# Graph attention and quantised feed-forward in one kernel: the transposes from TensorE to DMA, the row normalisation into PSUM, a rounding by int16 conversion

## Chip, cores and metric

The kernel runs on one core of one Trainium2 chip. The metric is the device time of one execution in microseconds (us): the median of several runs. A second number, the span, is the time from the first to the last instruction in the profiled execution.

## The reference

64 graphs of 128 nodes with 384 features. Each row is normalised, then goes through a masked attention over the graph's adjacency, and then through a feed-forward layer with 8-bit weights.

```python
def gnn(x, adj, W1, b1, W2, b2, W3, b3, W4, b4):      # x is layernorm(x)
    mask0, mask1 = adj == 0, adj == 1
    q, k = x @ W1.T + b1, x @ W2.T + b2
    att = einsum('bnd,bmd->bnm', q, k) / 28.0
    dia = softmax(where(mask0, -1e9, att))
    prior = softmax(where(mask0, -1e9, 2.0 * adj + 4.0 * adj))
    fusion = softmax(where(mask0, -1e9, dia * prior))
    g_x1 = einsum('bnm,bmd->bnd', fusion, x) @ W3.T + b3
    no_self = softmax(where(mask1, -1e9, att))
    return g_x1 + einsum('bnm,bmd->bnd', no_self, g_x1) @ W4.T + b4
def ffn(x, weight_t, bias):                           # x is layernorm(x)
    x_int8 = clip(round(x / 0.02), -128, 127)
    return (x_int8 @ weight_t) * 0.0002 + bias
x = x + gnn(layernorm(x), adj, ...)
return x + ffn(layernorm(x), weight_t, bias)
```

## The kernel before

Every engine has a list written out by hand; semaphores alone tie the lists together. The work goes in 16 groups of G = 4 graphs, one group per step. A pass over one group is longer than a step: step t treats group t in its first stage (products with the weights, scores), group t - 1 in its second (softmaxes, output products, x1, the first residual sum) and group t - 2 in its third (quantise, product with the 8-bit weights wq, store). The steps 0 to 3 and 14 are written out, the others stand in a loop of two; step 15 and what follows it is `finish`.

Weights are folded beforehand, in `prep`: W1 and W2 to one matrix a (so that the scores are x a x), W3 and W4 W3 to yw. To keep precision, each f32 operand is split in a high f16 part (ScalarE writes `..._hi`) and a low part (VectorE subtracts and writes `..._lo`), and each product is three f16 matmuls per block of 128 features.

TensorE in a steady step, in order: eight y units (`y_unit`, nine matmuls of 384 or 385 columns each, x against yw) in a ring of four PSUM banks; the three q units (`q_unit`, x against a, 512 columns) around the rest: q 0, then four z units (`z_unit`, quantised rows against wq), the transposes `p_t` of the second softmax P (f32, 4) and `f_t` of the fusion softmax F (f16 high and low part, 8), q 1, the product `pf_t` of F and P, q 2, the transposes `transposes_x` of the next group's normalised rows (f32, 12), the four output units (`o_units`, 24 matmuls of 384 columns) and last the `scores` (36 matmuls of 128 columns). A transpose is a matmul against `ident` (lines 496, 556, 564); all other products are recorded at line 490.

What the others do for these transposes: GpSimd normalises the rows of the next group (`normalise`, L1388, f32 into xn in SBUF). Behind the transposes ScalarE copies PSUM to xt_hi (L798, three of 512), the transposed F (L845, one of 1024) and pt_hi (L840), and VectorE makes xt_lo (L1093) and pt_lo (L1191). GpSimd also adds the summed bias b34 to x, into a tile xb (`x_bias`, L1434); `x1_rows` on VectorE (L1075) adds it to the output product.

The quantiser: ScalarE scales and shifts x1 into v2 in f32 (`norm50`, L827, four per step), VectorE clips it (L1147), and rounds it by adding and subtracting 1.5 x 2^23 (L1153) into bf16 xq. SyncE then transposes xq to xqt by one DMA (L383), 12 tiles of 128 x 128.

Loads and stores go through SyncE's queue, in order: transpose of xq, store of group t - 2, load of x (L344) and adj (L350) two steps ahead. x_t has two slots. After every scores product VectorE first does `row_terms` and masks (`masked_scores`, lines 1100 to 1126), a chain of seven dependent instructions, before its other work.

Of the kernel before, what the change touches and what calls it, by code (L numbers as in the profile page):

```python
# [49 lines left out]
MAGIC = 1.5 * 2.0**23  # L50
XS = 16.0
PS = 4096.0
# [5 lines left out]
class Step:  # L58
# [4 lines left out]
    def __init__(self, eng, value, peeled):  # L63
        self.value = value
        self.peeled = peeled
        self.plus = {k: max(0, value + k) if peeled else value + k for k in (-2, -1, 0, 1, 2)}
        if not peeled:
            for k in self.plus:
                eng.compute_val(self.plus[k])
# [8 lines left out]
def build(nc, x, adj, W1, b1, W2, b2, W3, b3, W4, b4, Wq, bias, out):  # L78
# [5 lines left out]
    assert P == 128 and D % P == 0 and B % (2 * G) == 0 and D < 512  # L84

    with ExitStack() as ctx:
# [14 lines left out]
        q_bank = [ps[:, i, :] for i in (2, 1, 3)]  # L101

        pt_bank = [ps[:, i, :] for i in (3, 0)]
        ft_bank = [ps[:, i, :].bitcast(F16) for i in (0, 2)]
        gt_bank = [ps[:, i, :] for i in (2, 1)]
        xt_bank = [ps[:, i, :] for i in (0, 1, 2)]
# [26 lines left out]
        ident16 = sb("ident16", [P, P], F16)  # L133
# [18 lines left out]
        x_t = sb("x_t", [P, 2, G, D])  # L152
# [7 lines left out]
        xn = sb("xn", [P, G, D])  # L160
        xb = sb("xb", [P, 2, G, D])
# [26 lines left out]
        pn = sb("pn", [P, G, P])  # L188
        f_hl = sb("f_hl", [P, 2, G, P], F16)
        ft_hl = sb("ft_hl", [P, 2, G, P], F16)  # L190
        pt_hi = sb("pt_hi", [P, G * P], F16)
        pt_lo = sb("pt_lo", [P, G * P], F16)
# [10 lines left out]
        xq = sb("xq", [P, G, D], BF16)  # L203
        xqt = sb("xqt", [P, G, C, P], BF16)
# [4 lines left out]
        v2 = flat_w[:, 2 * G * D:3 * G * D].rearrange("p (g d) -> p g d", g=G)  # L209
# [10 lines left out]
        ident_cast = sem("ident_cast")  # L220
# [12 lines left out]
        v_ready = sem("v_ready")  # L233
        scales_ready = sem("scales_ready")
# [4 lines left out]
        x_loaded = sems("x_loaded", 2)  # L239
# [7 lines left out]
        xt_ps = sems("xt_ps", C)  # L247
        xt_hi_done = sems("xt_hi_done", C)
        xt_lo_done = sems("xt_lo_done", C)
# [28 lines left out]
        pt_ps = sem("pt_ps")  # L278
        ft_ps = sem("ft_ps")
        pt_hi_done = sem("pt_hi_done")  # L280
        pt_lo_done = sem("pt_lo_done")
        ft_done = sem("ft_done")
# [11 lines left out]
        vc_done = sem("vc_done")  # L294
# [10 lines left out]
        def steps(eng, step):  # L305
# [5 lines left out]
            for t in range(4):  # L311
                step(Step(eng, t, True), t % 2, t >= 1, t >= 2)
            with eng.Fori(0, (NG - 6) // 2) as i:
                for half in (0, 1):
# [1185 lines left out]
```

## Time and profile before

| | us |
|---|---|
| median of 3 runs | 516.99 (516.92 to 518.06) |
| the profiled execution's own time | 519.07 |
| its span | 516.6 |
| TensorE, matmul, busy | 488.2 (95%) |
| VectorE busy | 462.1 (89%) |
| ScalarE busy | 333.1 (64%) |
| GpSimd busy | 305.9 (59%) |
| granted TensorE clock, mean | 0.981 |
| DMA, queue q1, of 16 engines | 26.2% |

The span is what the profile's rows divide; the profiled execution's own time has 2.5 us around it. Shares of busy time are means over the whole span; a matmul's duration in a row overlaps with the next one, since they are pipelined, so that the start of one to the start of the next tells its cost.

### The profile page before, as it was taken

Reading aid. Unit: us, or ns where it says so; the run is one execution under the profiler, and the core shown is the slowest. Engines: PE = TensorE matmul, PEld = TensorE weight load, DVE = VectorE, ACT = ScalarE, POOL = GpSimd, SP = SyncE. Lnnn points to the kernel's source line nnn. Section 1 sums busy time; section 2 is a strip of 40 time slices with the busy share of each in tenths; the row PEclk is TensorE's granted clock in tenths of the full one; section 3 lists DMA queues with packets and bytes.
Section 4 is the critical chain, followed back from the end, with each engine's and each line's share of the span. In section 5 each row is a group of like instructions: output and inputs, shape, how many; then the busy total and the mean of one; then the engine's idle time right before and its main releaser. Section 6 shows DMA issues by size and latency. Waiting matters only on the chain.

```text
span 516.6 us, 10322 instructions
## 1 busy us (share of the span) xinstructions
PE 488.2 (95%) x3382; PEld 302.7 (59%) x3382; DVE 462.1 (89%) x1154; ACT 333.1 (64%) x855; POOL 305.9 (59%) x426
## 2 busy tenths in 40 slices
PE   6998999999999999999999999999999999998673
PEld 4555556565656566565656565665656565665341
DVE  2777889999999999999999999999999999987865
ACT  3535876758585877757584868767584858766531
POOL 0305276756666776756666666767666667764534
PEclk9999999999999999999999999999999999999876
DMA  8400203221414123122314132132214141110035
GB/s 266 137 2 1 82 2 99 76 83 37 139 30 143 34 78 96 61 81 67 106 30 142 30 114 58 61 92 80 81 30 142 30 142 31 63 32 1 0 92 153
DMA packets 53054, 39.09 MB, mean 76 GB/s; under 512 B 26522, under 2 KB 53027, under 8 KB 53027
## 3 DMA queue, kind: packets, MB, share of 16 engines
q1 hardware_dynamic: 53008, 38.75, 26.2%
q8 instruction: 13, 0.21, 0.2%
q14 instruction: 15, 0.11, 0.1%
q10 hardware_dynamic: 18, 0.00, 0.0%
HBM read 19.88 MB, written 12.58 MB: 63 GB/s over the span
## 4 chain that ended last, share of the span: by engine, by line
DVE 33%; ACT 25%; PE 15%; POOL 9%; issue 7%; DMA 1%; POOLq 0%; DVEq 0%; SPq 0%; ACTq 0%
PE ps L490 11%; ACT ex L780 9%; ACT w_in L827 6%; DVE x L1075 5%; DVE w_in L1069 5%; DVE st L1080 5%; ACT y_hi L775 5%; PE ps L496 4%; DVE q_lo L1086 4%; DVE f L1177 3%; ACT fexp L814 3%; POOL fn L1425 3%; POOL rs L1370 3%; ACT f_hl L836 2%; DVE f_hl L1186 2%
## 5 line engine op out<-in xcount | busy, mean ns | idle before, releaser
L490 PE MATMUL ps<-yw_hi,xt_hi 128*128 128x384 f16 (+1 forms) x384 | 125.2, 326 | 1.2 <-DVE xt_lo L1093 1.2
L490 PE MATMUL ps<-yw_hi,xt_lo 128*128 128x384 f16 (+1 forms) x384 | 124.9, 325 | 0.0
L490 PE MATMUL ps<-yw_lo,xt_hi 128*128 128x384 f16 (+1 forms) x384 | 124.9, 325 | 0.0
L775 ACT ACTIVATE y_hi<-ps 128x384 f16<-128x384 f32 (+1 forms) x128 | 57.2, 482 | 76.7 <-PE ps L490 76.6
L780 ACT ACTIVATE ex<-masked,ebias,k_att 128x128 f32<-128x128 f32 x192 | 92.1, 486 | 2.4 <-DVE ebias L1126 2.4
L1367 POOL TENSOR_SCALAR ve<-mv 128x4 f32<-128x4 f32 (+1 forms) x33 | 14.2, 430 | 118.6 <-DVE mv L1204 71.5
L1402 POOL TENSOR_TENSOR w_in<-x,brow 128x384 f32<-128x384 f32 x64 | 73.1, 1174 | 0.1
L1063 DVE TENSOR_TENSOR y_lo<-ps,y_hi 128x384 f16<-128x384 f32 (+1 forms) x128 | 68.5, 546 | 2.1 <-ACT y_hi L775 1.8
L1434 POOL TENSOR_TENSOR xb<-x_t,b 128x384 f32<-128x384 f32 x64 | 62.7, 1011 | 0.0
L490 PE MATMUL ps<-xt_lo,a_hi 128*128 128x512 f16 x144 | 54.6, 379 | 0.0
L490 PE MATMUL ps<-xt_hi,a_lo 128*128 128x512 f16 x144 | 54.6, 379 | 0.0
L490 PE MATMUL ps<-xt_hi,a_hi 128*128 128x512 f16 x144 | 54.6, 379 | 0.0
L490 PEld LDWEIGHTS ps<-yw_hi,xt_hi 128*128 128x128 f16 x384 | 37.2, 97 | 26.7 <-ACT c L724 1.8
L490 PEld LDWEIGHTS ps<-yw_hi,xt_lo 128*128 128x128 f16 x384 | 37.2, 97 | 25.4
L490 PEld LDWEIGHTS ps<-yw_lo,xt_hi 128*128 128x128 f16 x384 | 37.4, 97 | 24.0
L1388 POOL TENSOR_SCALAR xn<-x_t,rs,nm 128x384 f32<-128x384 f32 x64 | 48.9, 777 | 2.7 <-POOL nm L1375 2.7
L827 ACT ACTIVATE w_in<-x,nm,rs 128x384 f32<-128x384 f32 x64 | 40.2, 696 | 14.2 <-POOL nm L1375 14.2
L805 ACT ACTIVATE q_hi<-ps,c_s 128x512 f16<-128x512 f32 x48 | 32.7, 682 | 25.7 <-PE ps L490 25.7
L490 PE MATMUL ps<-wq,xqt 128*128 128x384 bf16 x192 | 37.1, 344 | 8.4 <-DMA xqt<-xq 8.4
L490 PE MATMUL ps<-y_hi,ft_hl 128*128 128x384 f16 x128 | 42.6, 338 | 1.5 <-issue 1.5
L1411 POOL TENSOR_TENSOR u<-ex 128x128 f32<-128x128 f32 x64 | 27.3, 458 | 26.3 <-ACT ex L780 26.3
L1075 DVE SCALAR_TENSOR_TENSOR x<-ps,k_out,xb 128x384 f32<-128x384 f32 x64 | 37.1, 600 | 0.8 <-PE ps L490 0.8
(140 smaller groups left out, 1159.2 us busy)
## 6 DMA issues: line engine op xcount, KB each, us to landing
x_t<-x SPq DMA_DIRECT2D x16, 768.0 KB, 4.6
out<-w_in SPq DMA_DIRECT2D x15, 768.0 KB, 3.6
adj_t<-adj SPq DMA_DIRECT2D x16, 256.0 KB, 4.8
w_in<-L_gnn_W SPq DMA_DIRECT2D x6, 192.0 KB, 3.7
w_in<-L_gnn_W SPq DMA_DIRECT2D x2, 576.0 KB, 9.5
out<-w_in SPq DMA_DIRECT2D x4, 192.0 KB, 2.9
brow<-L_gnn_b SPq DMA_DIRECT2D x2, 192.0 KB, 6.7
xqt<-xq SPq DMA_TRANSPOSE x17, 3.7
```

The lines of the kernel that those rows point to most:

```text
L490: mm = pe.matmul(acc, st, mv, start=(opens and n == 0), stop=(closes and n == len(pairs) - 1))
L775: nc.scalar.activation(y_hi[:, half, i, lo:hi], ring_w[n % 4][:, 0:hi - lo], ACT.Copy).then_inc(y_hi_done[n], 1)
L780: ins = nc.scalar.activation(ex[:, kind, i], masked[:, kind, i], ACT.Exp, bias=ebias[:, kind, i:i + 1], scale=k_att[:], accum_out=esum[:, ...
L805: nc.scalar.activation(q_hi[:, j, :], q_bank[j], ACT.Identity, bias=c_s[:, j:j + 1]).then_inc(q_hi_done[j], 1)
L827: ins = nc.scalar.activation(v2[:, i], x1[:, half, i], ACT.Identity, bias=nm2[:, i:i + 1], scale=rs2[:, i:i + 1])
L1063: nc.vector.tensor_tensor(y_lo[:, half, i, lo:hi], ring_w[n % 4][:, 0:hi - lo], y_hi[:, half, i, lo:hi], ALU.subtract).then_inc(y_lo_done[ ...
L1069: nc.vector.scalar_tensor_tensor(o_t[:, half, n], ring_w[n][:, 0:D], EFF_SCALE, o_t[:, half, n], ALU.mult, ALU.add).then_inc(out_done[n], 1)
L1075: nc.vector.scalar_tensor_tensor(x1[:, 1 - half, n], ring_w[n][:, 0:D], k_out[:], xb[:, 1 - half, n], ALU.mult, ALU.add).then_inc(x1_done[ ...
L1388: ins = nc.gpsimd.tensor_scalar(xn[:, i], x_t[:, (half + ahead) % 2, i], rs1[:, i:i + 1], nm1[:, i:i + 1], ALU.mult, ALU.add)
L1402: ins = nc.gpsimd.tensor_tensor(o_t[:, half, i], x1[:, half, i], brow[:, 2, :], ALU.add)
L1411: ins = nc.gpsimd.tensor_tensor(u[:, i], ex[:, DIA, i], ex[:, PRIOR, i], ALU.mult)
L1434: ins = nc.gpsimd.tensor_tensor(xb[:, half, i], x_t[:, half, i], b34[:], ALU.add)
```

## The change

Four things at once.

1. **No transpose on TensorE behind `prep`.** ScalarE normalises the rows (`x_norm`) from x_t into PSUM banks 0 to 2, two groups ahead, copies them rounded to f16 and with the order of blocks changed into xh (`x_high`); VectorE subtracts and writes xl (`x_low`). Two DMA transposes bring xh and xl to xt_hi and xt_lo. P is split before it is transposed (`p_high`, `p_low`), and P and F go through a DMA transpose of 8 tiles each. For groups 0 and 1 x_norm writes into ex in SBUF.
2. **int16.** norm50 writes v2 as int16, and one instruction clips it into bf16 xq. xq and xqt lie over y32.
3. **Step 0 in eight banks**, in the order of units 0, 2, 4, 6, 1, 3, 5, 7; some scalars and the bias sum move behind the first units.
4. **Bias into x_t.** x_t has four slots, x is loaded three groups ahead, GpSimd adds b34 in place. GpSimd also takes five small instructions from VectorE: `sums_product`, two of `prior_terms`, two of `row_terms`.

The lists are reordered around it: scores stand ahead of the output units on TensorE, ScalarE begins a step with the exponentials, and the dependent small instructions of VectorE stand between the x1 rows. The loop is now over four steps; step 15 is a full step.

```diff
+            def normalised_t(t, half, made, src, dst, into):
+
+                sp.wait_ge(ident_ready, 1)
+                sp.wait_ge(made, t + 2)
+                sp.wait_ge(s_ps, t + 0)
+                sp.dma_start_transpose(dst[:, 1 - half].rearrange("p c (g m) -> p (c g) m", g=G),
+                                       src[:].rearrange("p c g m -> p (c g m)")).then_inc(into, 16)
...
+            def f_t(t):
+
+                sp.wait_ge(ident_ready, 1)
+                sp.wait_ge(f_lo_done, t + 0)
+                sp.wait_ge(o_ps[G - 1], t - 1)
+                sp.dma_start_transpose(ft_hl[:].rearrange("p h g m -> p (h g) m"),
+                                       f_hl[:].rearrange("p h g m -> p (h g m)")).then_inc(ft_in, 16)
...
-            def step(t, half, b, c):
-                ys_and_q0(t, half, b, c)
+            def step(t, quarter, b, c):
+                half = quarter % 2
+                if is_first(t):
+                    first_ys(t, half)
+                else:
+                    ys(t, half, b, c)
+                if within(t, 1) and not is_first(t):
+                    pe.wait_ge(xl_done, t + 2)
+                for j in range(C):
+                    if is_first(t):
+                        pe.wait_ge(y_lo_done[FIRST[j]], 1)
+                    q_unit(half, j)
...
                 if b:
-                    pe.wait_ge(scores_read, t + 0)
-                    p_t(t)
-                    f_t(t)
-                q_unit(half, 1)
-                if b:
                     pe.wait_ge(q_lo_done[0], t + 1)
                     pf_t(t)
-                pe.wait_ge(pt_lo_done, t + 0)
-                q_unit(half, 2)
-                transposes_x(t, b)
+                    pe.wait_ge(scores_read, t + 0)
+                scores(t, half)
                 if b:
                     o_units(t, half, c)
-                scores(t, half)
...
+            def x_norm(t, ahead):
+
+                act.wait_ge(nm1_done, t + (ahead + 1))
+                act.wait_ge(xl_done, t + ahead)
+                if ahead == 2:
+                    act.wait_ge(gt_lo_done, t + 0)
+                    for j in range(C):
+                        act.wait_ge(q_lo_done[j], t + 1)
+                for i in range(G):
+                    ins = nc.scalar.activation(xn_of(t, ahead)[:, i], x_t[:, x_slot(t, ahead), i], ACT.Identity,
+                                               bias=nm1[:, i:i + 1], scale=rs1[:, i:i + 1])
+                ins.then_inc(xn_done, 1)
...
-                nc.vector.tensor_scalar(xq[:, lo:hi], v2[:, lo:hi], MAGIC, -MAGIC, ALU.add, ALU.add
+                nc.vector.tensor_scalar(xq[:, lo:hi], v2[:, lo:hi], 127.0, -128.0, ALU.min, ALU.max
                                         ).then_inc(xq_done, 1)
...
+            def x_bias(t, quarter, ahead):
+
+                pool.wait_ge(xn_done, t + (ahead + 1))
                 for i in range(G):
-                    ins = nc.gpsimd.tensor_tensor(xb[:, half, i], x_t[:, half, i], b34[:], ALU.add)
+                    row = x_t[:, (quarter + ahead) % 4, i]
+                    ins = nc.gpsimd.tensor_tensor(row, row, b34[:], ALU.add)
                 ins.then_inc(xb_done, 1)
```

In `finish` the order is now, on TensorE: pf_t of the last group, its output units, all eight z units; on SyncE: the transposes of P, F and xq of group 14, the store of group 14, then the last transposes of xq in two halves and the four stores of group 15.

The order on SyncE in a steady step (x_t and adj_t are the loads, out the store; y names the tile over which xq and xqt now lie). Before:

```order
L383 DMA_TRANSPOSE xqt<-xq 128x12x128
L394 ISA
L394 DMA out<-w_in 128x4x384
L344 ISA
L344 DMA x_t<-x 128x4x384
L350 ISA
L350 DMA adj_t<-adj 128x4x128
```

Now:

```order
L407 DMA_TRANSPOSE xt_hi<-xh 128x12x128
L407 DMA_TRANSPOSE xt_lo<-xl 128x12x128
L416 DMA_TRANSPOSE y<-y 128x12x128
L424 DMA_TRANSPOSE pt_hl<-p_hl 128x8x128
L432 DMA_TRANSPOSE ft_hl<-f_hl 128x8x128
L451 ISA
L451 DMA out<-w_in 128x4x384
L377 ISA
L377 DMA adj_t<-adj 128x4x128
L371 ISA
L371 DMA x_t<-x 128x4x384
```

Four transposes join the one; the load of x is last.

The order on VectorE at the end of a step, from the second product's low part to the last row statistics (x stands for x1, w_in for the output tile). Before:

```order
L1196 SCALAR_TENSOR_TENSOR gt_lo<-ps,gt_hi 128x512
L1086 SCALAR_TENSOR_TENSOR q_lo<-ps,c_s,q_hi 128x512
L1093 TENSOR_TENSOR xt_lo<-ps,xt_hi 128x512 x3
L1075 SCALAR_TENSOR_TENSOR x<-ps,k_out,xb 128x384 x2
L1080 BN_STATS st<-x 128x6
L1075 SCALAR_TENSOR_TENSOR x<-ps,k_out,xb 128x384
L1080 BN_STATS st<-x 128x6
L1075 SCALAR_TENSOR_TENSOR x<-ps,k_out,xb 128x384
L1080 BN_STATS st<-x 128x6 x2
L1204 BN_AGGR mv<-st 128x2 x4
```

Now:

```order
L1228 SCALAR_TENSOR_TENSOR gt_lo<-ps,gt_hi 128x512
L1137 TENSOR_TENSOR masked<-ps,bound 128x512
L1138 TENSOR_TENSOR masked<-ps,bound 128x512
L1117 SCALAR_TENSOR_TENSOR x<-ps,k_out,x_t 128x384
L1148 TENSOR_REDUCE ps<-masked 128x8
L1117 SCALAR_TENSOR_TENSOR x<-ps,k_out,x_t 128x384
L1154 SCALAR_TENSOR_TENSOR ps<-ps,k_att,r 128x8
L1117 SCALAR_TENSOR_TENSOR x<-ps,k_out,x_t 128x384
L1160 TENSOR_TENSOR ebias<-r,ps 128x8
L1117 SCALAR_TENSOR_TENSOR x<-ps,k_out,x_t 128x384
L1122 BN_STATS st<-x 128x6 x4
```

The masks and maxima, which stood at the head of the next step, have moved in front of and between the x1 rows; the means of the row statistics now stand behind the next step's first y_low.

## Rows read from the trace of the kernel before

**Rows 1.** The page's first part: busy us, share of the span, instructions, by engine.

```profile
PE 488.2 (95%) x3382; PEld 302.7 (59%) x3382; DVE 462.1 (89%) x1154; ACT 333.1 (64%) x855; POOL 305.9 (59%) x426
```

**Rows 2.** Windows: stretch, its us, busy per engine, PEclk, DMA share, GB/s.

```profile
150.00:450.00 300.00, 299.19 (x2156) 187.25 (x2155) 288.22 (x722) 208.73 (x539) 200.68 (x273) 1.00 0.27 77
486.00:496.00 10.00, 8.05 (x40) 4.95 (x41) 6.16 (x17) 5.23 (x8) 6.98 (x10) 0.52 0.22 79
```

**Rows 3.** Chain in order of time: start us, us, what; x transposes.

```profile
101.86 1.25 PE ps L496 x8
...
446.80 1.25 PE ps L496 x8
```

**Rows 4.** Timeline of TensorE, one steady step: start us, us, what.

```profile
210.72 0.60 PE L556 MATMUL ps<-ident,pn 128*128 128x128 f32 x4
...
211.61 0.38 PE L490 MATMUL ps<-xt_hi,a_hi 128*128 128x512 f16 x1
...
216.16 1.93 PE L496 MATMUL ps<-ident,xn 128*128 128x128 f32 x12
217.92 0.33 PE L490 MATMUL ps<-y_hi,ft_hl 128*128 128x384 f16 x1
...
223.84 0.33 PE L490 MATMUL ps<-yw_hi,xt_hi 128*128 128x384 f16 x1
```

**Rows 5.** Groups by form, VectorE: busy us, mean ns, idle before.

```profile
L1093 DVE TENSOR_TENSOR xt_lo<-ps,xt_hi 128x512 f16<-128x512 f32 x48 | 30.0, 677 | 1.3 <-ACT xt_hi L798 1.3
...
L1153 DVE TENSOR_SCALAR xq<-w_in 128x1536 bf16<-128x1536 f32 x15 | 18.9, 1263 | 0.0
...
L1147 DVE TENSOR_SCALAR w_in<-w_in 128x1536 f32<-128x1536 f32 x15 | 16.8, 1120 | 5.6 <-ACT w_in L827 5.6
...
L1140 DVE TENSOR_TENSOR allm<-mx_prior,neg_s 128x4 f32<-128x4 f32 x16 | 6.7, 420 | 0.6
...
L1103 DVE SCALAR_TENSOR_TENSOR r<-rsum_hl,r_k,beta_s 128x4 f32<-128x4 f32 x16 | 3.6, 223 | 0.6
```

**Rows 6.** Groups by form, ScalarE and GpSimd.

```profile
L780 ACT ACTIVATE ex<-masked,ebias,k_att 128x128 f32<-128x128 f32 x192 | 92.1, 486 | 2.4 <-DVE ebias L1126 2.4
...
L1388 POOL TENSOR_SCALAR xn<-x_t,rs,nm 128x384 f32<-128x384 f32 x64 | 48.9, 777 | 2.7 <-POOL nm L1375 2.7
...
L827 ACT ACTIVATE w_in<-x,nm,rs 128x384 f32<-128x384 f32 x64 | 40.2, 696 | 14.2 <-POOL nm L1375 14.2
...
L798 ACT ACTIVATE xt_hi<-ps 128x512 f16<-128x512 f32 x48 | 27.8, 595 | 1.5 <-PE ps L496 1.4
...
L845 ACT ACTIVATE ft_hl<-ps 128x1024 f16<-128x1024 f16 x16 | 16.3, 1019 | 0.8 <-PE ps L564 0.8
```

**Rows 7.** DMA: the tile xqt, the page's issues, SyncE's timeline.

```profile
L383 SPq DMA_TRANSPOSE xqt<-xq x17: 1212/1433/1536, 88.1 to 508.7; - x17
...
DMA to landing us min/median/max: 2.7/3.7/3.9
...
x_t<-x SPq DMA_DIRECT2D x16, 768.0 KB, 4.6
out<-w_in SPq DMA_DIRECT2D x15, 768.0 KB, 3.6
...
220.03 0.38 SPq L344 DMA_DIRECT2D x_t<-x  x1
220.60 0.37 SPq L350 DMA_DIRECT2D adj_t<-adj  x1
```

**Rows 8.** Timeline of TensorE, end of step 0.

```profile
48.65 1.53 PE L496 MATMUL ps<-ident,xn 128*128 128x128 f32 x12 [1.39 <-POOL xn L1388]
...
52.17 0.32 PE L490 MATMUL ps<-yw_hi,xt_hi 128*128 128x384 f16 x1
```

**Rows 9.** Timeline of TensorE and VectorE after the last full step.

```profile
482.76 0.33 PE L490 MATMUL ps<-wq,xqt 128*128 128x384 bf16 x1
...
497.40 1.14 DVE L1075 SCALAR_TENSOR_TENSOR x<-ps,k_out,xb 128x384 f32<-128x384 f32 x2 [0.43 <-PE ps L490]
```

More of the change, by code:

```diff
@@ new lines, in first_step @@
+            def first_step(t, half):
+                for n in FIRST[0:4]:
+                    y_high(t, half, n)
+                weights_high()
+                y_high(t, half, FIRST[4])
+                x_norm(t, 1)
+                y_high(t, half, FIRST[5])
+                x_high(t, 1)
+                y_high(t, half, FIRST[6])
+                bounds(t, half)
+                y_high(t, half, FIRST[7])
+                value_biases()
+                for j in range(C):
+                    q_high(t, j)
+                exp_prior(t)
+                x_norm(t, 2)
+                x_high(t, 2)
+                weights_q()
@@ L973, in prep @@
                     greatest(i, y32[:, i, 0:D])
+                first = Step(dve, 0, True)
+                for i in range(G):
+                    stats1(first, 0, 0, i)
+                means1(first, 0)
                 dve.wait_ge(prep_sb, 2 * C + 1)
@@ L977, in prep @@
                                           .to_broadcast([P, C, P])).then_inc(bwide_ready, 1)
-                first = Step(dve, 0, True)
-                for i in range(G):
-                    stats1(first, 0, 0, i)
-                means1(first, 0)
                 for i in range(C):
@@ L1235, in to_q0 @@
+                if b and within(t, 1):
+                    x_low(t, 1)
                 if b:
                     sums_noself(t)
-                y_low(t, half, 5)
-                if ahead:
-                    stats1(t, half, 1, 2)
+                y_low(t, half, 2)
+                y_low(t, half, 3)
+                keeps(t, half)
                 if b:
                     fusion(t, prev)
-                if ahead:
-                    stats1(t, half, 1, 3)
+                if within(t, 2):
+                    stats1(t, quarter, 2, 0)
@@ L1244, in to_q0 @@
+                if b:
+                    fusion_sum(t)
+                if within(t, 2):
+                    stats1(t, quarter, 2, 1)
+                if c:
+                    quantise_all(t)
+                y_low(t, half, 4)
+                y_low(t, half, 5)
+                if b:
+                    p_low(t)
+                if within(t, 2):
+                    stats1(t, quarter, 2, 2)
+                    stats1(t, quarter, 2, 3)
                 y_low(t, half, 6)
                 y_low(t, half, 7)
-                if ahead:
-                    means1(t, 1)
+                if within(t, 2):
+                    means1(t, 2)
```

726 lines of the change are left out of this document (349 added, 377 removed).

## The prediction

> **What bounds the kernel now.** I read the page's busy line first, then the busy time by stretches, then the chain of waits in order of time, then TensorE's and VectorE's instructions of one steady step, last the DMA views. The busy line puts TensorE at 95% and VectorE at 89% of the span [rows 1]. A share is an average, so the next view matters more: from 150 to 450 us TensorE is busy 299.19 of 300 us at granted clock 1.00 (the 2.4 GHz level), VectorE 288.22, ScalarE 208.73, GpSimd 200.68 [rows 2]. The chain repeats itself without drift: the x transposes of two steps stand at 101.86 and 446.80 us, twelve steps apart [rows 3], so a step takes 344.94 / 12 = 28.75 us. TensorE is the bound of every step from 2 to 14; VectorE, with 288.22 / 300 x 28.75 = 27.62 us per step, is 1.13 us behind it. ScalarE has 20.0 and GpSimd 19.2 us per step.
>
> The reader should see in one step of TensorE [rows 4] where the transposes stand. From 210.72 to 211.61 it transposes P and F (0.89 us), from 216.16 to 217.92 the x of the next step (1.76 us). With 217.92 to 223.84 (5.92 us) come the output products and the scores, and 223.84 is the start of the next step. That start is step 7, so step 2 begins at 223.84 - 5 x 28.75 = 80.1 us and step 15 at 453.8 us; its output products end at 482.76, where the first product with wq of the end begins [rows 9].
>
> **TensorE's part of the change: the main term.** All 24 transposes leave TensorE, nothing is added, and the other products of a step are the same ones. That is 0.89 + 1.76 = 2.65 us per step, all of it on the path, since TensorE is never idle. Floor of the new step: 28.75 - 2.65 = 26.10 us. I take 26.2, with 0.1 for waits on semaphores between the engines.
>
> **Does VectorE still fit under it?** The three xt_lo instructions (30.0 / 16 = 1.88 us per step) become one x_low over the same 1536 elements; as high as now, 1.88, is the upper bound, and one start instead of three makes it somewhat less. The clip (1.12) goes, allm (0.42) goes to GpSimd, and four small ones of about 0.22 (one of them is shown) go there too [rows 5]. p_low replaces pt_lo one for one. The quantiser's 1.26 us stays as a bound from above, its int16 input excludes a cost above that, and nothing is the bound from below; I take 1.26, its nearest row. VectorE: 27.62 - 1.12 - 0.42 - 0.88 = 25.2 us, under 26.1. The Trainium skill (VectorE: DVE Perf Modes, The perf-mode tier table) has tensor_scalar on 16-bit data in SBUF at four elements a cycle, which I estimate at 0.55 us for this quantiser and so 24.5 us for VectorE; no row here shows that mode, and the forecast would be the same by it.
>
> **ScalarE and GpSimd.** ScalarE loses xt_hi (27.8 / 16 = 1.74) and the copy of F transposed (1.02), gains four row normalisations, bounded by norm50's 40.2 / 16 = 2.51 us [rows 6] (into PSUM instead of SBUF: a little less or the same), and x_high, one copy of 1536 elements, bounded by the three it replaces (1.74) and by nothing. Sum 20.0 - 1.74 - 1.02 + 2.51 + 1.74 = 21.5 us: it fits as a total. Its place is tighter than its total. Behind the last piece TensorE gives it (P times F), it has gt_hi (one copy of 512, 27.8 / 48 = 0.58), four exponentials (92.1 / 48 = 1.92), the normalisation (2.51) and x_high (1.74), 6.8 us, and TensorE reaches the next step after 5.92 us. So ScalarE comes to the next step's exponentials some 0.9 us into it. VectorE, which has two masks, a row maximum, four x1 rows and two small terms between, delivers their bias about 0.5 us into it (scores end 3.9 us before the step does, and this list is some 4.4 us, an estimate from the present one). The loss is 0.4 us at the head of a list that has over 4 us of idle time before its next fixed point, the q copies; I cost it at nothing, and name it as the first cover to go. GpSimd loses the normalisation, 48.9 / 16 = 3.1 us per step [rows 6], gains five small ones and fits with under 18 us. x_bias now writes into x_t itself, and with four slots the load of x comes three steps ahead, so it hides.
>
> **The DMA queue.** SP issues five transposes per step instead of one: x hi and lo (12 tiles each), the quantised rows (12), P (8), F (8). Now 12 tiles take 1.43 us of SP's time and land 3.7 us after issue; the six-tile ones of the end take 2.7 [rows 7]. Issue time per step: 5 x 1.43 + 3 x 0.38 = 8.3 of 26.2 us. Where they are waited for: x hi and lo are issued right behind the load of x at the head of a step and needed a whole step later: hidden, over half a step of cover. P is made well before F. F is ready when f_low ends. Between that and the end of gt_lo, for which the output products wait anyway, stand nine instructions of VectorE (mx_prior, three q_low, four final, gt_lo), 0.6 us each by the size of an xt_lo: 5.4 us. Eight tiles land between 2.7 and 3.7 us after issue, I take 3.2. That leaves 2.2 us of cover, so I cost it at nothing; each us by which F came later than that would be a us of the period.
> The row says 12 tiles in 3.7 us, 0.3 us per tile with the fixed part. The Trainium skill (VectorE: DVE Perf Modes, The three transpose paths) gives 390 ns for a 128x128 transpose on TensorE and 1309 ns by DMA. By that price one after another, 52 tiles would be an estimated 68 us per step, which this row contradicts by a factor of four.
>
> **Head.** Step 0 runs in eight banks, so its products no longer wait for copies, but VectorE's list in it gains x_low and four more row statistics ahead of the q_low that release the scores. Gone at best are the 1.39 us wait and the 1.53 us of transposes at 48.65 [rows 8]; at worst it is 2 us longer. I leave it: step 1 begins at 52.17 as now. Step 1 lasts 80.1 - 52.17 = 27.9 now and 25.3 without its transposes. Step 2 begins at 77.5 us, 2.6 earlier.
>
> **Steps 2 to 15.** Now 482.76 - 80.1 = 402.7 us; then 14 x 26.2 = 366.8 us: -35.9.
>
> **End.** From the last output product of step 15 to the last store it is 516.6 - 482.76 = 33.8 us now, with the granted clock at 0.52 (near the 1.2 GHz level) from 486 to 496 [rows 2] and the first x1 rows at 497.40 [rows 9]. There F cannot hide: its landing (about 3.2) takes the place of a pass over TensorE and ScalarE of about 2. TensorE has less to do beforehand and may run its 24 output products at the low level for longer; they are some two thirds of the 5.92 us, so at half the clock at most 3.9 us more. The store of the group before now stands ahead of the last transposes. The clip goes (half of 1.12). I take +2.2 us; bounds -1 and +6.
>
> **Sum** against the profiled execution: -2.6 - 35.9 + 2.2 = -36.3, span 516.6 to 480.3, its own time 519.07 to 482.8. The median of the runs, 516.99, lies 2.1 below the profiled one: 480.7 us.
>
> **Rivals.**
> *A second bound just above the floor.* VectorE has 25.2 us of work, and today 1.13 us of small gaps beside it. If it keeps these and the 0.4 us by which ScalarE comes late reaches it together with one wait for the p copy of about the same size, the step is 25.2 + 1.13 + 0.9 = 27.2. Then 14 x 1.0 = 14 more: 494.7 us. For it: VectorE is the engine from which everything else is released; against it: its order was rearranged so that x1 rows stand between the dependent small ones.
> *The transposes queue up one behind another: slower.* Place: the SP queue. If a transfer moved only after the one before had landed, a step would hold three of 3.7, two of about 3.2, two loads at 4.6 and a store at 3.6, together 30.3 us [rows 7]. From 28.75 on it is slower than now. 480.7 + 14 x (30.3 - 26.2) = 538 us. Against it: the loads of x and adj are issued at 220.03 and 220.60 [rows 7], 0.57 us apart, without a wait for the landing in between; at x's 4.6 us a queue that moved one at a time would have shown here already.
> *The gain is given back in full* (F lands 2.6 us too late in each step, through a store or a load ahead of it): 517 us. Nothing stands ahead of it in the order of the queue but P.
> *Below the range:* step 0 takes all its 2.9 us and the end shrinks: about 472 us.
> That the change doesn't do what it says I exclude for the transposes: the order of instructions has no transpose left in the steps on TensorE.
>
> **Chances.** Forecast 0.60 (its own range 473 to 488), second bound 0.28, queue 0.05, given back 0.02, below 0.05. The range 473 to 499 takes in the floor of 26.1 with a short end, and a step of 27.2 with an end of 6 more; outside are 0.05 below, 0.07 at 517 and over, and some 0.08 of the second case. A measurement here tells 0.3%, 1.6 us, from no change. Faster: 0.60 + 0.28 + 0.05 = 0.93; within it 0.02; slower 0.05.
>
> **What would show it.** Right: steady steps 26.1 to 26.4 us apart, no matmul against ident in them, TensorE over 99% busy from 150 to 430, VectorE near 24.5 to 25.3 us per step, the transposes of F landing 1 to 3 us before the output products. Wrong: TensorE waiting in each step, on ft_hl or pt_hl (the queue), on q_lo or gt_lo (VectorE), or ScalarE's exponentials starting over 1.5 us after the scores' bias is ready.

## The result, and the profile after

The changed kernel takes 509.13 us (median of 4 runs, 508.46 to 509.59), the kernel before beside it 517.48: a ratio of 0.984, 95% interval 0.9823 to 0.9857. It is faster, by 8.4 us or 1.6%, where 36.3 us were forecast. The time lies outside the range of 473 to 499.

The profiled execution took 508.46 us with a span of 506.7. First the page's busy line after the change, and the stretch of steady steps (columns as in [rows 1] and [rows 2]).

```profile
PE 455.3 (90%) x2998; PEld 267.3 (53%) x2998; DVE 456.4 (90%) x1025; ACT 356.3 (70%) x870; POOL 274.4 (54%) x442
```

```profile
150.00:430.00 280.00, 265.53 (x1823) 155.79 (x1822) 276.03 (x608) 214.03 (x528) 170.07 (x270) 1.00 0.56 124
```

TensorE is no longer busy all the time: 265.53 of 280 us, where [rows 2] had 299.19 of 300. VectorE nearly is, with 276.03 of 280. The bound has moved from TensorE to VectorE. The chain of waits says how long a step is (start us, us, what):

```profile
327.74 9.95 PE ps L553 x60
...
340.39 3.38 DVE f L1206 x8
...
355.88 9.95 PE ps L553 x60
```

The same piece of TensorE, 9.95 us, comes back after 28.14 us. [Rows 3] gave 28.75, the forecast was 26.2. Between them the chain runs through 3.38 us of VectorE's fusion (f, line 1206). Its group, and three more groups that VectorE has in every step: keep0 and keep1 (lines 996 and 997, two masks made from adj) and the quantiser (line 1185) (busy us, mean ns of one | idle before):

```profile
L1206 DVE SCALAR_TENSOR_TENSOR f<-keep,allm,fexp 128x128 f32<-128x128 f32 x64 | 49.5, 825 | 1.2 <-ACT fexp L838 1.2
...
L997 DVE TENSOR_SCALAR keep<-adj_t 128x512 f32<-128x512 int32 x16 | 17.9, 1120 | 0.0
...
L1185 DVE TENSOR_SCALAR y<-w_in 128x1536 bf16<-128x1536 int16 x15 | 15.8, 1052 | 3.2 <-ACT w_in L853 3.2
...
L996 DVE TENSOR_SCALAR keep<-adj_t 128x512 f32<-128x512 int32 x16 | 10.0, 624 | 0.0
```

The same fusion, and the same two keeps, in the kernel before:

```profile
L1177 DVE SCALAR_TENSOR_TENSOR f<-keep,allm,fexp 128x128 f32<-128x128 f32 x64 | 18.8, 349 | 2.6 <-ACT fexp L814 0.6
...
L958 DVE TENSOR_SCALAR keep<-adj_t 128x512 f32<-128x512 int32 x16 | 6.7, 418 | 0.0
L959 DVE TENSOR_SCALAR keep<-adj_t 128x512 f32<-128x512 int32 x16 | 6.6, 415 | 0.0
```

The instructions are unchanged, 128x128 and 128x512 with the same inputs. The fusion takes 825 ns instead of 349, keep1 1120 instead of 415, keep0 624 instead of 418. That is 4 x 0.476 + 0.705 + 0.206 = 2.8 us per step that the forecast doesn't have, against 0.2 that it has too much at the quantiser. VectorE's work comes to 276.03 / 280 x 28.14 = 27.74 us per step instead of the forecast's 25.2; with 0.4 us of gaps that is the step.

The timeline of one steady step tells when it happens. VectorE (start us, us, what), the accumulator reads between the fusions left out:

```profile
198.53 1.22 DVE L997 TENSOR_SCALAR keep<-adj_t 128x512 f32<-128x512 int32 x1
199.67 1.08 DVE L1206 SCALAR_TENSOR_TENSOR f<-keep,allm,fexp 128x128 f32<-128x128 f32 x1
...
201.69 1.08 DVE L1206 SCALAR_TENSOR_TENSOR f<-keep,allm,fexp 128x128 f32<-128x128 f32 x1
...
202.70 0.34 DVE L1206 SCALAR_TENSOR_TENSOR f<-keep,allm,fexp 128x128 f32<-128x128 f32 x1
```

and GpSimd in the same stretch:

```profile
197.28 1.04 POOL L1465 TENSOR_TENSOR pn<-ex,rsum 128x512 f32<-128x512 f32 x1
198.28 4.34 POOL L1421 TENSOR_TENSOR w_in<-x,brow 128x384 f32<-128x384 f32 x4
203.68 1.04 POOL L1472 TENSOR_TENSOR fn<-f,rf 128x512 f32<-128x512 f32 x1 [1.06 <-DVE rf L1214]
```

The four GpSimd additions of the bias to x1 (w_in<-x,brow) run from 198.28 to 202.62. As long as they run, a fusion takes 1.08 us and one starts every 1.0 us, the pace of the additions. The one behind them takes 0.34 us. In the kernel before, the additions stood ahead of GpSimd's u product, beside VectorE's clip, quantiser and y_lo, and the fusion ran between pn and fn, with GpSimd idle:

```profile
207.91 0.35 DVE L1177 SCALAR_TENSOR_TENSOR f<-keep,allm,fexp 128x128 f32<-128x128 f32 x1
```

```profile
205.99 1.04 POOL L1418 TENSOR_TENSOR pn<-ex,rsum 128x512 f32<-128x512 f32 x1 [1.36 <-DVE rsum L1170]
208.56 1.04 POOL L1425 TENSOR_TENSOR fn<-f,rf 128x512 f32<-128x512 f32 x1 [1.53 <-DVE rf L1182]
```

**Theory S**, for the experiments: a VectorE instruction that reads two tensors from SBUF, or copies SBUF data at the fast rate (keep does 512 columns in 0.42 us, where p_lo takes 0.68 for as many), can't run while GpSimd works on SBUF; it waits for the GpSimd instruction in flight. That fits a rule of the Trainium skill (SBUF — State Buffer, Who interferes with whom): one port pair is shared by the two engines and is locked for a whole instruction. **Rivals**: C, the fusion is slower for another reason, such as the traffic of the transposes (DMA share 0.56 instead of [rows 2]'s 0.27); R, the two engines share a rate, whatever the size of an instruction.

### The profile page after: what moved, and what is told of

Read it like the earlier page. It is cut to its first block, busy times and chain, and to the rows that moved or that the text cites. A ratio compares the mean times of both kernels' runs of the same rounds, so it can differ in the third digit from the quotient of the medians.

```text
span 506.7 us, 9625 instructions
## 1 busy us (share of the span) xinstructions
PE 455.3 (90%) x2998; PEld 267.3 (53%) x2998; DVE 456.4 (90%) x1025; ACT 356.3 (70%) x870; POOL 274.4 (54%) x442
## 4 chain that ended last, share of the span: by engine, by line
PE 41%; DVE 36%; issue 11%; ACT 5%; DMA 4%; POOL 3%; DVEq 0%; SPq 0%; POOLq 0%; ACTq 0%
PE ps L553 39%; DVE f L1206 8%; DVE q_lo L1128 5%; DVE st L970 4%; DVE y_lo L1105 4%; DVE y L1185 3%; DMA y<-y 2%; DVE mx_prior L1173 2%; DVE masked L1167 2%; DVE keep L996 1%; PE ps L503 1%; DVE p_hl L1223 1%; ACT y_hi L786 1%; ACT ex L791 1%; DVE xl L987 1%
## 5 line engine op out<-in xcount | busy, mean ns | idle before, releaser
L553 PE MATMUL ps<-yw_hi,xt_hi 128*128 128x385 f16 (+1 forms) x384 | 125.3, 326 | 2.4 <-DMA xt_lo<-xl 1.8
L553 PE MATMUL ps<-yw_hi,xt_lo 128*128 128x385 f16 (+1 forms) x384 | 125.0, 326 | 0.0
L553 PE MATMUL ps<-yw_lo,xt_hi 128*128 128x385 f16 (+1 forms) x384 | 124.9, 325 | 0.0
L1421 POOL TENSOR_TENSOR w_in<-x,brow 128x384 f32<-128x384 f32 x64 | 68.9, 1105 | 0.0
L1395 POOL TENSOR_SCALAR ve<-mv 128x4 f32<-128x4 f32 (+1 forms) x33 | 11.8, 358 | 102.5 <-DVE mv L980 94.1
L1480 POOL TENSOR_TENSOR x_t<-x_t,b 128x384 f32<-128x384 f32 x64 | 61.9, 1001 | 0.6 <-DVE b L1093 0.6
L1206 DVE SCALAR_TENSOR_TENSOR f<-keep,allm,fexp 128x128 f32<-128x128 f32 x64 | 49.5, 825 | 1.2 <-ACT fexp L838 1.2
L553 PE MATMUL ps<-wq,y 128*128 128x384 bf16 x192 | 36.0, 339 | 14.1 <-DMA y<-y 13.5
L853 ACT ACTIVATE w_in<-x,nm,rs 128x384 int16<-128x384 f32 x64 | 40.0, 695 | 11.5 <-POOL nm L1403 11.5
L1117 DVE SCALAR_TENSOR_TENSOR x<-ps,k_out,x_t 128x384 f32<-128x384 f32 x64 | 38.9, 611 | 6.3 <-PE ps L553 5.7
```

What stands on the lines that cost most here:

```text
L553: mm = pe.matmul(acc, st, mv, start=(opens and n == 0), stop=(closes and n == len(pairs) - 1))
L853: ins = nc.scalar.activation(v2[:, i], x1[:, half, i], ACT.Identity, bias=nm2[:, i:i + 1], scale=rs2[:, i:i + 1])
L1117: nc.vector.scalar_tensor_tensor(x1[:, (quarter - 1) % 2, n], ring_w[n][:, 0:D], k_out[:], x_t[:, (quarter - 1) % 4, n], ALU.mult, ALU.add ...
L1206: ins = nc.vector.scalar_tensor_tensor(f2[:, i], keep0[:, prev, i], allm[:, i:i + 1], fexp[:, i], ALU.max, ALU.mult, accum_out=fsum[:, i:i ...
L1421: ins = nc.gpsimd.tensor_tensor(o_t[:, half, i], x1[:, half, i], brow[:, 2, :], ALU.add)
L1480: ins = nc.gpsimd.tensor_tensor(row, row, b34[:], ALU.add)
```

## The experiments

All ratios are against the kernel before, run on the same chip. The step is the mean distance of VectorE's mx_prior over nine to twelve steady steps. VectorE's work per step is its busy time from 150 to 430 us, divided by 280, times the step.

### The additions behind fn

```diff
-                    x1_bias(half, (0, G))
                 if b:
                     f_norm(t)
+                    x1_bias(half, (0, G))
```

> The four GpSimd additions of the bias to x1 go behind GpSimd's fn instead of ahead of it, nothing else moves. Theory S (VectorE's operations whose two inputs both lie in SBUF, and its copies of SBUF data that run at the fast rate, wait for the GpSimd addition in flight): the fusion (128x128) falls from 825 to about 350 ns, keep from 0.60 and 1.12 to about 0.42 us, some of it is lost again where p_lo, the quantiser or the masked prior now stand beside the additions (up to 1 us a step); step 26.3 to 27.2 us instead of 28.13, total 483 to 496. Rival C (the fusion is slower for another reason, the traffic of the DMA transposes or the place of its inputs): fusion stays at 0.8 us and the total within 2 us of 509.

483.39 us, ratio 0.9357 (0.9311 to 0.9403). A second set of runs gave 484.66, 0.9364 (0.9332 to 0.9396). One GpSimd call in another place is worth 25 us. The stretch, the groups, and GpSimd's additions, which now stand behind fn (from 218.17) and the last fusion (to 217.53):

```profile
150.00:430.00 280.00, 279.91 (x1972) 170.03 (x1969) 267.01 (x645) 226.55 (x573) 182.25 (x283) 1.00 0.56 128
```

```profile
L1206 DVE SCALAR_TENSOR_TENSOR f<-keep,allm,fexp 128x128 f32<-128x128 f32 x64 | 18.6, 342 | 1.2 <-ACT fexp L838 1.2
...
L1223 DVE SCALAR_TENSOR_TENSOR p_hl<-pn,p_hl 128x512 f16<-128x512 f32 x16 | 16.5, 1029 | 5.9 <-ACT p_hl L867 5.7
```

```profile
219.17 4.63 POOL L1421 TENSOR_TENSOR w_in<-x,brow 128x384 f32<-128x384 f32 x4
```

TensorE is busy for 279.91 of 280 us again and the step is 26.12 us: the floor of 26.10 that the prediction worked out from [rows 4], and a little below the 26.3 to 27.2 expected. VectorE has 24.9 us of work. What now meets the additions is p_lo (the low part of P, line 1223), 1029 ns where it was 675: the loss has moved, and shrunk to about one instruction. Of the keeps, keep1 is back at 415 ns, as expected. keep0 is not (717 ns): it begins while pn runs. The DMA share is still 0.56 and the fusion is fast, so rival C is out.

### The additions at the end of the step

They now add to the x1 that the step itself makes, row by row as VectorE delivers it.

```diff
-                    x1_bias(half, (0, G))
...
                 if within(t, 1):
                     x_bias(t, quarter, 1)
+                if b:
...
+                    for i in range(G):
+                        pool.wait_ge(x1_done[i], t + 0)
+                        ins = nc.gpsimd.tensor_tensor(o_t[:, 1 - half, i], x1[:, 1 - half, i], ...)
```

> The four additions of the bias to x1 go to the end of the step that makes x1, beside VectorE's x1 rows (one input in PSUM), row maxima and bn_stats. Theory S: none of these waits for GpSimd, so fusion about 0.35 us, keep 0.42, p_lo 0.68; VectorE's work per step falls by about 3 us to 24.7, TensorE's 26.10 becomes the bound of the step; total 509 - 14 x 2.0 = 481, 478 to 488. Rival C: fusion stays at 0.8, total within 2 us of 509. Rival Q (the waits of the z units for the quantised transposes, or those for the u product, which now starts some 0.3 us later, end the step): fusion is fast, but the step stays above 27 us, total above 494.

483.21 us, ratio 0.9325 (0.9298 to 0.9352); step 26.10, VectorE 24.65 us. One step of VectorE beside the additions, and GpSimd:

```profile
209.12 1.22 DVE L1148 TENSOR_REDUCE ps<-masked 128x8 f32<-128x1024 f32 x1
...
211.50 0.61 DVE L1117 SCALAR_TENSOR_TENSOR x<-ps,k_out,x_t 128x384 f32<-128x384 f32 x1
```

```profile
209.35 1.00 POOL L1512 TENSOR_TENSOR w_in<-x,brow 128x384 f32<-128x384 f32 x1 [0.70 <-DVE x L1117]
210.94 2.93 POOL L1512 TENSOR_TENSOR w_in<-x,brow 128x384 f32<-128x384 f32 x3 [0.59 <-DVE x L1117]
```

The x1 rows have one input in PSUM, the row maximum has one input; they keep the 0.61 and 1.22 us that they have in the changed kernel too, where next to no GpSimd work stands beside them. The fusion is at 343 ns and p_lo at 689, as expected; keep0 still meets pn and takes 810 ns instead of the expected 0.42 us. VectorE's work is between the prediction's 24.5 and 25.2 us. With a step of 26.10 us rival Q (above 27) is out, and C with it. That both positions give the same time, with 0.25 us of VectorE's work between them, says that TensorE is the bound in both.

### The kernel before with the additions beside its fusion

The additions leave their place ahead of the u product.

```diff
-                    x1_bias(half, (0, G))
                 if b:
                     exps_product(t)
                     p_norm(t)
+                    x1_bias(half, (0, G))
                     f_norm(t)
```

> The kernel before, with the four additions of the bias to x1 moved between GpSimd's pn and fn, so that they run beside the fusion there; no DMA transposes of P, F or the quantised rows are in it. Theory S: the fusion goes from 349 ns to about 1.0 us, three of four, that is some 2 us more of VectorE in a step, and fn comes 2 to 4 us later; total 519 to 550, the VectorE share up. Rival C: fusion stays at 0.35 us, the total rises only by what the later fn costs.

563.41 us, ratio 1.0876 (1.0837 to 1.0914). The fusion of one step, and GpSimd's additions:

```profile
219.18 0.93 DVE L1177 SCALAR_TENSOR_TENSOR f<-keep,allm,fexp 128x128 f32<-128x128 f32 x1
...
221.05 1.07 DVE L1177 SCALAR_TENSOR_TENSOR f<-keep,allm,fexp 128x128 f32<-128x128 f32 x1
```

```profile
218.97 4.00 POOL L1402 TENSOR_TENSOR w_in<-x,brow 128x384 f32<-128x384 f32 x4
```

Without a DMA transpose of P, F or x the fusion is at 0.93 to 1.07 us. The step goes from 28.75 to 31.95 us. The total rose more than expected (519 to 550): fn comes late as well, and how much of the rise is its share was not separated. The effect shows in the other kernel too, with the sign turned and without the rest of the change. The same trace shows its reverse: the clip and the quantiser, which the additions have left, fall from 1120 and 1263 ns in [rows 5] to 960 and 950:

```profile
L1147 DVE TENSOR_SCALAR w_in<-w_in 128x1536 f32<-128x1536 f32 x15 | 14.4, 960 | 5.6 <-ACT w_in L827 5.6
L1153 DVE TENSOR_SCALAR xq<-w_in 128x1536 bf16<-128x1536 f32 x15 | 14.3, 950 | 0.0
```

### The additions in pieces of another size

Twelve of 128 columns, and one of 1536, in the changed kernel's place.

```diff
-                    ins = nc.gpsimd.tensor_tensor(o_t[:, half, i], x1[:, half, i], brow[:, 2, :], ALU.add)
+                    for j in range(C):
+                        ins = nc.gpsimd.tensor_tensor(o_t[:, half, i, j * P:(j + 1) * P], x1[:, half, i, j * P:(j + 1) * P], ...)
```

> The additions of the bias to x1 stay where they are, but as 12 of 128 columns instead of 4 of 384. Theory S in the form of a wait for the instruction in flight: each VectorE operation there waits at most for a GpSimd addition of about 0.36 us, so the fusion takes 0.4 to 0.7 us and the keeps 0.45 to 0.8; total 490 to 502. Rival R (both engines share the port's rate, whatever the size of an instruction): the fusion stays at about 1.08 us beside the additions and the total at 509 or, as more instructions cost GpSimd more, above. Rival C: no change.

485.60 us, ratio 0.9375 (0.9345 to 0.9405), step 26.12. That is better than the theory's 490 to 502, since the loss left VectorE just under TensorE (25.2 us of work). keep1 takes 644 ns, and some of the gain is not the fusion's: the quantiser now meets short additions instead of fn and takes 636 ns instead of 1052. The group of the fusion, and that of the additions:

```profile
L1206 DVE SCALAR_TENSOR_TENSOR f<-keep,allm,fexp 128x128 f32<-128x128 f32 x64 | 29.4, 511 | 1.2 <-ACT fexp L838 1.2
```

```profile
L1422 POOL TENSOR_TENSOR w_in<-x,brow 128x128 f32<-128x128 f32 x192 | 99.3, 552 | 0.0
```

> The additions of the bias to x1 stay where they are, as one instruction of 1536 columns instead of four of 384. Theory S (a VectorE operation of that kind waits until the GpSimd instruction in flight has ended): one operation, the keep that meets it, takes about 4.2 us, the fusion behind it 0.35 us each; VectorE loses 3.5 to 4 us a step instead of some 3, total 508 to 522. Rival R (the two share a rate): keep about 1.1 and fusion about 1.08 us as in the changed kernel, total 507 to 511.

514.63 us, ratio 0.9927 (0.9896 to 0.9959), step 28.57. One step of VectorE and of GpSimd:

```profile
202.95 3.66 DVE L997 TENSOR_SCALAR keep<-adj_t 128x512 f32<-128x512 int32 x1
206.53 0.34 DVE L1206 SCALAR_TENSOR_TENSOR f<-keep,allm,fexp 128x128 f32<-128x128 f32 x1
```

```profile
202.71 3.62 POOL L1421 TENSOR_TENSOR w_in<-x,brow 128x1536 f32<-128x1536 f32 x1
```

keep1 starts 0.24 us into the addition of 3.62 us and ends 0.28 us after it: it has waited for all of it, and the fusion behind it runs at 0.34. The same 1536 columns cost one VectorE instruction 3.2 us (3.66 - 0.42) when they come as one, keep1 and three fusions 0.7 to 0.8 each when they come as four, and as twelve keep1 0.23 (644 instead of 415 ns) and all four fusions 0.17 each (511 instead of 342 ns). Rival R, a shared rate, doesn't give this; a wait for the GpSimd instruction in flight does. It also says that the small form costs least, if the place can't be changed: GpSimd itself pays for it, 6.34 us instead of 4.34 in a step.

### Which GpSimd instructions hold VectorE

The additions at the end of the step, and in their old place four instructions whose result nobody reads.

```diff
+                        ins = nc.gpsimd.tensor_scalar(scratch[:, i], brow[:, 2, :], 1.0, None, ALU.mult)
```

> The kernel with the additions at the end of the step (483.2), with four more GpSimd instructions in each step where the additions were: a float32 multiplication of 128x384 by a constant into a scratch tile that nothing reads, one tensor input instead of two. Theory S1 (any GpSimd instruction on SBUF holds VectorE back): the fusion takes the length of one of these, 0.7 to 0.8 us, VectorE loses 1.5 to 2.5 us a step, total 488 to 502. Theory S2 (only a GpSimd instruction with two tensor inputs does): fusion 0.35 us, total 483 to 486.

485.63 us, ratio 0.9356 (0.932 to 0.9392), step 26.57 in the profiled execution, which was the longest of the four (488.28 us).

```profile
219.71 0.72 DVE L999 TENSOR_SCALAR keep<-adj_t 128x512 f32<-128x512 int32 x1
220.35 0.34 DVE L1208 SCALAR_TENSOR_TENSOR f<-keep,allm,fexp 128x128 f32<-128x128 f32 x1
```

```profile
219.47 5.09 POOL L1500 TENSOR_SCALAR scratch<-brow 128x384 f32<-128x384 f32 x4
```

The fusion mostly isn't held (mean 394 ns), though the one at 220.35 starts and ends inside the first multiplication (219.47 to 220.82); the keep is, by half (682 ns for keep1). The four multiplications take 5.09 us, 1.27 each, against 0.78 for GpSimd's normalisation of the same size in [rows 6]: in this pairing GpSimd may be the one that waits, which is not shown. The total lies in S2's range. The instructions speak for S2 with the fusion, and for neither with the keeps. What VectorE mainly loses here is p_lo: the multiplications hold back fn, p_lo meets it, and takes 1268 ns instead of 689.

The kernel before has such a pair in every step too. The masked prior, with two tensors from SBUF, runs beside the normalisation, a GpSimd instruction with one tensor input, and neither shows a wait (0.74 us, where it took 1.37 beside GpSimd additions in step 15; and 3.10 for four, the 0.78 each of its whole group):

```profile
214.11 0.74 DVE L1133 SCALAR_TENSOR_TENSOR masked<-adj_t,six_s,bound 128x512 f32<-128x512 int32 x1
```

```profile
212.94 3.10 POOL L1388 TENSOR_SCALAR xn<-x_t,rs,nm 128x384 f32<-128x384 f32 x4 [0.17 <-POOL nm L1375]
```

```diff
+                        ins = nc.gpsimd.memset(scratch[:, i], 0.0)
```

> The kernel with the additions at the end of the step (483.2), with four GpSimd memsets of 128x384 into a scratch tile in each step where the additions were: GpSimd instructions that write SBUF and read nothing. Theory: they hold nothing, keeps 0.42, fusion 0.35, p_lo 0.69 us wherever they run beside them, total 483 to 485. Rival: any GpSimd access to SBUF costs VectorE, as the one-input multiplications did with the keeps (0.68 us), total 485 to 490.

490.90 us, ratio 0.947 (0.9433 to 0.9507), step 26.68.

```profile
221.21 2.12 DVE L998 TENSOR_SCALAR keep<-adj_t 128x512 f32<-128x512 int32 x1
```

```profile
221.56 1.49 POOL L1500 MEMSET scratch<- 128x384 f32 x4
```

My theory was wrong here, and the total lies just above the rival's 485 to 490. keep0 starts while pn runs, and then waits through all four memsets, until 223.05: 2.12 us, mean 1955 ns. Memsets read nothing and hold it all the same. Back to back they don't let it in between; the additions did let VectorE in. The fusion didn't meet them, so whether they hold it too is open.

### The quantiser

> The kernel before with the int16 quantiser alone: ScalarE writes int16, VectorE clips and copies in one pass. VectorE does 1.1 + 0.2 to 0.7 us less a step. TensorE bounds that kernel's step (28.75), so the sum says no change in the steps and up to 1 us at the end: 515 to 518. Rival: VectorE sets part of the step there, then 500 to 512.

In the kernel before: ScalarE writes v2 as int16, and one pass of min and max takes the place of two.

```diff
-                    clip((0, G))
...
-                    dve.wait_ge(vc_done, t - 1)
...
-                nc.vector.tensor_scalar(xq[:, lo:hi], v2[:, lo:hi], MAGIC, -MAGIC, ALU.add, ALU.add
+                nc.vector.tensor_scalar(xq[:, lo:hi], v2[:, lo:hi], 127.0, -128.0, ALU.min, ALU.max
```

515.05 us, ratio 0.9937 (0.9916 to 0.9958). The step stays at 28.74, though VectorE's work falls from 27.6 to 26.4 us: TensorE bounds it. The 3 us (518.31 to 515.05) lie outside the steady steps; where was not looked for.

> The kernel with the additions behind fn (483.4), with the quantiser of before put back: ScalarE writes float32, VectorE clips and adds and takes off the rounding constant in two passes. VectorE's 24.7 to 25.2 us a step grow by 0.9 to 1.6 us. Theory P (TensorE's 26.10 bounds the step and VectorE has just that much left): total 483 to 487. Rival V (VectorE, which must also wait for its inputs, is the next bound at once): step 26.6 to 27.4, total 490 to 502.

The reverse of that diff, in the kernel with the additions behind fn. 510.65 us, ratio 0.9867 (0.9829 to 0.9904), step 28.03, VectorE 27.45 us. More than both theories gave: both passes and p_lo met the additions.

> The kernel with the additions at the end of the step (483.2) and the float32 quantiser of before in two passes. In the run with the additions behind fn the two passes took 1.38 and 1.60 us and p_lo 1.40, all beside the additions, and the step was 28.03. Theory S: away from the additions the passes take about 1.0 and 0.9 to 1.3 us and p_lo 0.69, VectorE's work goes from 24.6 to 25.5 to 26.0 us a step, under or at TensorE's 26.10; step 26.1 to 26.5, total 483 to 490. Rival V (the two passes and the wait between them are what VectorE has no room for, wherever the additions stand): step 27 or more, total above 495.

493.52 us, ratio 0.9531 (0.9491 to 0.9572), step 26.75, between the two theories. Beside the additions, in the run before this one, the clip took 1380 ns on average and the second pass 1605. Away from them:

```profile
L1194 DVE TENSOR_SCALAR w_in<-w_in 128x1536 f32<-128x1536 f32 x15 | 22.0, 1464 | 4.6 <-ACT w_in L854 4.6
...
L1188 DVE TENSOR_SCALAR y<-w_in 128x1536 bf16<-128x1536 f32 x15 | 14.4, 960 | 1.1
```

The clip still meets fn and takes 1464 ns, the second pass meets nothing and takes 960. VectorE's work is 26.08 us, just under TensorE's 26.10, and the step comes out 0.65 above it. So VectorE does not come down to a step without gaps: where it sets the pace they are 0.4 us (the changed kernel) to 0.7 us (here). The int16 quantiser is worth 10 us (493.52 against 483.21) once the additions are out of the way, and in the kernel before nothing in the steps.

### A shorter end

```diff
+                quantised_t(t2, t2 - 1, (0, 2))
+                quantised_t(t2, t2 + 0, (2, G), xqt_rest)
                 for i in range(G):
                     sp.wait_ge(out_done[i], NG - 1)
                 sp.dma_start(out_dram[NG - 2], o_t[:, 0]).then_inc(stored[0], 16)
-                quantised_t(t2, t2 - 1, (0, 2))
-                sp.wait_ge(xqt_loaded, landed(t2, -1))
-                quantised_t(t2, t2 + 0, (2, G))
...
-                for n in range(G):
-                    final(t1, 0, n, ...)
                 for h in range(2):
...
                     quantise((2 * h, 2 * h + 2))
...
+                    for n in (2 * h, 2 * h + 1):
+                        final(t1, 0, n, ...)
```

> The kernel with the additions behind fn, and behind the last step another order: VectorE quantises each half of the last rows ahead of two of the four final sums that stood in front of the first half, and SP issues the second half's DMA transpose without waiting for the first to land (it counts on a semaphore of its own). If the last transpose overlaps the first, it lands about 2 us earlier and the first about 1 us earlier: total 481 to 482.5 instead of 483.4. Rival: the transposes of one queue are worked off one behind the other, so that only the 1 us of the earlier quantiser is left: 482.4 to 483.4.

> The kernel with the additions behind fn once more, beside the one with the shorter tail on the same chip: 483 to 484, step 26.10. It is the measure for the 1 to 2 us that the tail is worth.

481.53 us, ratio 0.9302 (0.9271 to 0.9333), against 484.66 for the same kernel with the old end on the same chip: 3.1 us, the fastest version here. The old end and the new one, in the chain of waits:

```profile
469.90 3.61 DMA y<-y
473.53 2.82 DMA y<-y
```

```profile
469.57 2.79 DMA y<-y
```

In the old end the chain has two landings, 3.61 and 2.82 us, one behind the other; in the new one it has one. From the end of the last x1 row to the end of the span it is 13.2 us instead of 15.9 in the profiled executions. The total is in the theory's range, but not by the overlap that it named. In the new end the first half's transpose is issued at 466.78 and has landed when TensorE begins with it at 469.65; the second is issued at 469.57, right behind its quantiser pass (to 469.51). So the two hardly overlapped, and whether the queue would work them off together stays open. What fell away is the second half's wait with its rows ready: in the old end its quantiser pass was done at 470.91 and its transpose began at 473.53. The quantiser's first half no longer meets the additions (0.36 us instead of 1.20). Which of the three edits (the quantiser's place, the wait, the store behind the transposes) brought how much wasn't tried.

## Why the prediction was wrong

**TensorE's part was right.** The 2.65 us of transposes left the path, and the floor of 26.10 us stands: 26.12 with the additions behind fn, 26.10 at the end of the step. The wait of 0.1 us allowed for was not needed. In the changed kernel itself TensorE waits, for the quantised rows and for q_lo, both VectorE's work; a wait on q_lo is one of the signs that the prediction named for being wrong (start us, us, what, idle before):

```profile
209.10 2.12 PE L553 MATMUL ps<-wq,y 128*128 128x384 bf16 x12 [0.44 <-DMA y<-y]
...
212.76 0.22 PE L553 MATMUL ps<-xt_hi,q_hi 128*128 128x128 f16 x1 [0.56 <-DVE q_lo L1128]
```

**The step that failed is "Does VectorE still fit under it?"**, with its sum "27.62 - 1.12 - 0.42 - 0.88 = 25.2 us". Every term of it is the duration of an instruction where it stood before. With the additions out of the way VectorE has 24.65 us, so 25.2 was 0.5 high for that case. The sum leaves out that the change also moves GpSimd's list against VectorE's, and that the same instruction takes 0.35 or 1.07 us by what GpSimd does at that moment. The fusion and the keeps stood in it at their old durations, and cost 2.8 us more. Measured, VectorE has 27.74 us. The prediction's rival of a second bound had the form of the result, VectorE's work plus its gaps; its price (step 27.2, 494.7 us) started from the same 25.2. Its gaps of 1.13 + 0.9 were too large (0.4 in the changed kernel, 0.7 with the float quantiser and the additions at the end of the step), its work too small by 2.5.

The profile of before had a hint that I didn't read. In step 15 the masked prior stands beside GpSimd's additions of another bias, and takes 1.37 us where its group's mean is 798 ns:

```profile
470.80 1.37 DVE L1133 SCALAR_TENSOR_TENSOR masked<-adj_t,six_s,bound 128x512 f32<-128x512 int32 x1 [0.33 <-ACT bound L768]
```

```profile
468.27 4.76 POOL L1434 TENSOR_TENSOR xb<-x_t,b 128x384 f32<-128x384 f32 x4
```

And the prediction's own prices for the clip and the quantiser, 1.12 and 1.26 us, were already slowed by the additions: away from them, in the kernel before, they take 0.96 and 0.95.

**Int16 quantiser.** The nearest row (1.26 us) was taken; the trace shows 1052 ns on average. In step 15 it starts 0.16 us before fn, with GpSimd idle, and takes 0.55 us. It is fn that is longer there, 1.28 us instead of 1.04:

```profile
454.90 0.55 DVE L1185 TENSOR_SCALAR y<-w_in 128x1536 bf16<-128x1536 int16 x1
```

```profile
455.06 1.28 POOL L1472 TENSOR_TENSOR fn<-f,rf 128x512 f32<-128x512 f32 x1 [0.73 <-DVE rf L1214]
```

The 0.55 us is to the digit the estimate that the prediction worked out from the Trainium skill (VectorE: DVE Perf Modes, The perf-mode tier table). In the steady steps the pass starts behind the start of fn and takes about 1.17 us. So the fast rate is real, and a GpSimd instruction that is under way can hold it up.

**The queue did not bound the step.** With the additions moved TensorE is busy for 279.91 and 280.00 of 280 us, with all five transposes in each step. F lands 3.0 us after issue (3.2 forecast); x high takes 6.1, and has a step of cover. These are medians from issue to landing in the DMA view of the kernel after.

**Head, steps and end**, against the prediction's -2.6, -35.9 and +2.2. Step 2 begins at 78.26 us (-1.8), the last output product of step 15 ends at 468.81 (402.7 becomes 390.5: -12.2), and the end takes 37.9 us (+4.1, within the bounds of -1 and +6): -9.9, the difference of the spans. With the additions behind fn it is -2.4, -36.7 (from 77.74 to 443.69) and +4.0: -35.1. So of the 26.4 us that are missing from the forecast gain 23.7 lie in steps 2 to 15, and the two small terms missed by 0.8 and 1.9. With the additions moved, the steps missed nothing: -36.7 against -35.9, and the span of 481.5 is near the forecast 480.3. The shorter end takes 3.1 us back (median against median), where the end was 4.0 longer than before; what makes up the rest was not tried, nor was the head. The start of step 2 and the last output product of step 15, in the kernel after:

```profile
78.26 0.33 PE L553 MATMUL ps<-yw_hi,xt_hi 128*128 128x384 f16 x1
...
468.49 0.32 PE L553 MATMUL ps<-y_hi,gt_lo 128*128 128x384 f16 x1
```

## What to carry to other kernels

A duration from the trace belongs to its neighbours as well as to its instruction. Before adding up an engine's list for a new order, lay VectorE's SBUF-to-SBUF instructions against GpSimd's in the new order, and put GpSimd's long ones beside VectorE work that reads PSUM or reduces. Where the same group has two durations in the trace of before, find out what stood beside the slow one; an engine that seems to have a microsecond to spare may not.

## What the runs showed of the hardware that I had not expected

- VectorE's scalar_tensor_tensor of 128x128 with its tensors in SBUF takes 0.34 us with GpSimd idle and 1.07 us beside GpSimd additions of 128x384, one start per addition. tensor_scalar copies (keep, quantiser, clip) are held too, and an addition of 3.62 us holds one until it ends.
- bn_stats, reductions, and instructions with one input in PSUM kept their durations beside the same additions (x1 row 0.61 us, row maximum 1.22).
- It goes both ways: the additions took 1.00 us each at the end of the step (at 209.35), 1.17 on average behind fn, and 1.43 (5.74 us for four) beside the float quantiser's passes.
- GpSimd memsets, which read nothing, hold a VectorE copy through four of them in a row. The Trainium skill (SBUF — State Buffer, Who interferes with whom) says that a copy in a fast mode contends with any GpSimd instruction, which this agrees with; it says also that two SBUF inputs contend with a GpSimd instruction that reads SBUF, and there GpSimd instructions with one tensor input are not as it says: the fusion ran beside the multiplication at 0.34 us in three of the four of that step, and at 0.58 in the other, and the masked prior ran beside the normalisation at 0.74 us in the kernel before. Why was not tried.
